# Attention and feed-forward of an AdaLN transformer layer: one block in place of two, head groups written out, the attention gate multiplied into w_out

### What does this kernel compute?

```python
sa, ca, ga, sb, cb, gb = split(silu(c) @ wmod)          # six rows of 512
ga = (2 * (ga >= 0) - 1) * maximum(abs(ga), 0.25)       # gb likewise
h = layernorm(x) * (1 + ca) + sa
q, k, v = heads(h @ w_qkv + b_qkv)
y = softmax(causal(q @ k.T * 32 ** -0.5)) @ v
x = x + ga * (y @ w_out + b_out)
h = layernorm(x) * (1 + cb) + sb
gate, up = split(h @ dequant(gate_up).T)                # 2 x 1408
z = (silu(gate) * up) @ dequant(down).T
out = x + gb * z / sqrt(mean(z * z) + 1e-6)
```

### What does the change do?

`phase_b` and `phase_c` become one function and one block, with buffers at fixed addresses, many of them used first by attention and then by the feed-forward. The loop over two passes is written out as four groups with constant semaphore counts, and no units run behind the last group's. The gate is multiplied into `w_out` on GpSimd in the last group's steps, so that the product with the gate row after the out-projection is gone; the gate rows come by a small DRAM round trip in place of matmuls. The first chunk's y is loaded and its first two tiles are split during the last steps, and TensorE goes from the last sums to the first out-product; the normalization of the last chunk of heads moves into the feed-forward's first chunk. The low part of the down weights is loaded in three parts after attention's last step. At the end, square root, scaling and sum go row tile by row tile, and the last hidden tile and last sum go to VectorE.

```diff
-    ROUND = [(s, c, k) for s in range(2) for c in range(NC) for k in range(STEPS[c])]
-    TODO = [x for s in range(3) for c in range(NC) for x in units(s, c)][AHEAD:AHEAD + NMX]
+    ROUND = [(g, c, k) for g in range(NG) for c in range(NC) for k in range(STEPS[c])]
+    UNIT = [x for g in range(NG) for c in range(NC) for x in units(g, c)]
...
+        first, end = (0, START[0, 3] - 3) if g == 0 else (START[g - 1, 3] - 2, START[g, 3] - 2)
...
+    WO_AT = {START[LAST, 1] + 2 * k: k for k in range(KT)}
+    BIAS_AT = START[LAST, 2] + 2
+    SPLIT_AT = {START[LAST, 3] - 1: 0, START[LAST, 3]: 1}
...
         @block.gpsimd
+            def gate_out_weights(k):
...
+                nc.gpsimd.tensor_tensor(wo_stage[:, k, :], wo_stage[:, k, :], gate_rows[:, 0, :], ALU.mult)\
+                  .then_inc(wo_split, 1)
...
+            pool.wait_ge(step_done, NG * NSTEP + NSTEP + PR)
+            pool.wait_ge(down_out, 16 * NG * DOWN_PIECES)
+            for (a, b), loaded in zip(LO_PARTS, lo_loaded):
+                pool.dma_start(w_dn_lo[:, a:b, :], io["w_dn_lo"].rearrange("p (t o) -> p t o", t=IT)[:, a:b, :])\
+                  .then_inc(loaded, 16)
...
         @block.scalar
+            nc.scalar.preload_act_table(ACT.Sqrt)
+            act.wait_ge(consts_c, 2)
+            deviation(0)
+            copy_out(LAST, NC - 1)
             act.wait_ge(scaled, 1)
-            deviation(0)
             for f in range(KT):
                 modulate(0, f)
...
-            root(NC - 1)
+                act.wait_ge(rows_squared, (NC - 1) * TC + t + 1)
+                nc.scalar.activation(rms[:, 0, t:t + 1], sq[:, t:t + 1], ACT.Sqrt, bias=eps[:, 1:2],
+                                     scale=DOWN_SCALE ** 2 / D).then_inc(rms_done, 1)
...
         @block.vector
-            def gate_product(i, t):
-                nc.vector.tensor_tensor(prod[:, t % 2, :], front_bank(i, t)[:, :], gate_rows[:, 0, :], ALU.mult)\
             def residual(i, t):
-                nc.vector.tensor_tensor(row_tile(i, t), row_tile(i, t), prod[:, t % 2, :], ALU.add)\
+                nc.vector.tensor_tensor(row_tile(i, t), row_tile(i, t), front_bank(i, t)[:, :], ALU.add)\
...
+                    if first and 1 <= o <= KT:
+                        normalize_heads(LAST, NC - 1, o - 1)
...
+            hidden_last(NC - 1, IT - 1)
+            rows_last(NC - 1)
...
         @block.tensor
-            with pe.Fori(0, NG // 2) as u:
-                round_(u)
...
+            for at, (g, c, k) in enumerate(ROUND):
+                todo = PLAN[at]
+                cut = [len(todo) * n // 4 for n in range(5)]
+                scores(g, c, k, (0, 1))
+                maxima(todo[cut[0]:cut[1]])
+                if at:
+                    values_product(at - 1)
+                maxima(todo[cut[1]:cut[2]])
+                scores(g, c, k, (2, 3))
+                maxima(todo[cut[2]:cut[3]])
...
+            values_product(len(ROUND) - 1)
+            sums(len(ROUND) - 1)
             for t in range(TC):
-                products(0, t)
+                out_product(0, t)
             for f in range(KT):
                 transposes(0, f)
```

More of the change, by code:

```diff
@@ L458, in phase_b, with units @@
     NSTEP = sum(STEPS)
-    ROUND = [(s, c, k) for s in range(2) for c in range(NC) for k in range(STEPS[c])]
[L461 to L471, removed]
+    ROUND = [(g, c, k) for g in range(NG) for c in range(NC) for k in range(STEPS[c])]
+    START = {(g, c): ROUND.index((g, c, 0)) for g in range(NG) for c in range(NC)}
+    LAST = NG - 1
+    def units(g, c):
+        return [(g, c, t, j, b) for t in range(TC) for j in range(HG) for b in range(c + 1)]
+    UNIT = [x for g in range(NG) for c in range(NC) for x in units(g, c)]
     AHEAD = 44
-    BEFORE = (units(0, 0) + units(0, 1))[:AHEAD]
-    TODO = [x for s in range(3) for c in range(NC) for x in units(s, c)][AHEAD:AHEAD + NMX]
     PLAN = [[] for _ in ROUND]
     ROWS_AT = [[] for _ in ROUND]
-    for s, first, end in ((0, 0, START[0, 3] - 3), (1, START[0, 3] - 3, START[1, 3] - 2),
-                          (2, START[1, 3] - 2, len(ROUND) - 2)):
-        todo = [x for x in TODO if x[0] == s]
+    for g in range(NG):
+        todo = [x for x in UNIT[AHEAD:] if x[0] == g]
+        first, end = (0, START[0, 3] - 3) if g == 0 else (START[g - 1, 3] - 2, START[g, 3] - 2)
         for n, x in enumerate(todo):
@@ L485, in phase_b @@
                 ROWS_AT[at + 1].append(x[:2])
-                assert s == 2 or at + 1 < START[x[:2]]
+                assert at + 1 < START[x[:2]]
     ROW_ORDER = [(0, 0)] + [x for at in ROWS_AT for x in at]
[L489 to L494, removed]
-    PIECES_AT = [[] for _ in ROUND]
[L496 to L501, removed]
+    assert UNIT[len(units(0, 0)) - 1] == units(0, 0)[-1]
+    PIECE_ORDER = [(2 * u + s, p) for u in range(NG // 2)
+                   for s, p in sorted(((s, p) for s in range(2) for p in range(PIECES)),
+                                      key=lambda x: x[1] < PIECES - DOWN_PIECES)]
+    NPIECE = len(PIECE_ORDER)
+    PIECES_AT = [[] for _ in ROUND]
+    for n in range(NPIECE // 2):
+        PIECES_AT[START[0, 3] + 5 * n if n < 8 else START[1, 3] + 4 * (n - 8)].append(n)
+        PIECES_AT[START[2, 0] + 2 + 7 * n // 2].append(NPIECE // 2 + n)
+    GATES_AT = START[1, 0]
+    WO_AT = {START[LAST, 1] + 2 * k: k for k in range(KT)}
+    BIAS_AT = START[LAST, 2] + 2
+    SPLIT_AT = {START[LAST, 3] - 1: 0, START[LAST, 3]: 1}
     MX0 = 1000
@@ L515, in phase_b, with d_place, sb @@
+    def d_place(o, s, k):
+        return (o * (KT - 1) + k - 1) * 2 + s
+    LO_PARTS = ((0, 2), (2, 5), (5, IT))
+    HOME = 18432
     with ExitStack() as ctx:
-        def sb(name, shape, dt=F32):
-            return ctx.enter_context(nc.sbuf_tensor(name, shape, dt))
+        def sb(name, offset, shape, dt=F32):
+            return nc.alloc_sbuf_tensor_at(name, shape, dt, offset=HOME + offset)
         def sem(name):
             return ctx.enter_context(nc.semaphore(name))
-        q_st = [sb(f"q_st{s}", [P, HG, S], F16) for s in range(2)]
@@ L524, in phase_b @@
[L524 to L543, removed]
@@ new lines, in attention_and_feed_forward @@
+        y_lo = sb("y_lo", 169984, [P, 2, KT, P], F32R)
+        h_hi = sb("h_hi_c", 174336, [P, KT, C], F16)
+        h_lo = sb("h_lo_c", 178432, [P, KT, C], F16)
+        w_dn_lo = sb("w_dn_lo_sb", 69632, [P, IT, D], F32R)
+        ht = sb("ht_c", 92160, [P, KT, C])
+        gu = sb("gu", 100352, [P, 2, 2, C])
+        h1 = sb("h1", 108544, [P, 2, C])
+        h1_hi = sb("h1_hi", 112640, [P, HB, C], F32R)
+        h1_lo = sb("h1_lo", 118784, [P, HB, C], F32R)
+        squares = sb("squares", 124928, [P, D])
@@ new lines, in attention_and_feed_forward, with banks @@
+        w_gu = w_gu_all[:, :].rearrange("p (k n) -> p k n", k=KT)
+        w_dn = w_dn_all[:, :].rearrange("p (t o) -> p t o", t=IT)
+        sc_gu = sc[:, :].rearrange("p (o k) -> p o k", k=KT)
+        ident = keep["ident"]
+        def banks(*names):
+            with ExitStack() as stack:
+                return [stack.enter_context(nc.psum_tensor(name, [P, C], F32)) for name in names]
+        *heads_ps, y_ps, sum_ps = banks("mx_ps0", "mx_ps1", "mx_ps2", "sc_ps0", "sc_ps1", "sc_ps2", "y_ps", "sum_ps")
@@ L582, in phase_b @@
         decoded = sem("decoded")
[L583 to L628, removed]
@@ L1149, in _ @@
         def _(sp):
+            sp.dma_start(shift[:, :], io["shifts"]).then_inc(shift_loaded, 16)
+            for cols, loaded in ((slice(0, C), first_loaded[0]), (slice(C, 2 * C), first_loaded[1]),
+                                 (slice(2 * C, S), rest_loaded)):
+                for stack, tile, parts in ((k_st[0], KT, (0, 1, 0)), (q_st[0], 0, (0, 0, 1))):
+                    for n, part in enumerate(parts):
+                        sp.dma_start(stack[n * HD:(n + 1) * HD, :, cols],
+                                     io["qk_parts"][tile, part].rearrange("(j d) s -> d j s", j=HG)[:, :, cols])\
+                          .then_inc(loaded, 16)
+                if loaded is first_loaded[1]:
+                    for s in range(2):
+                        sp.dma_start(k_st[s][ROWM:ROWM + 1, :, :], io["minus_unit"]).then_inc(units_loaded, 16)
@@ new lines, in _, with load @@
+            sp.wait_ge(gates_sent, 16)
+            sp.dma_start(gate_rows[:, :, :].rearrange("p g d -> p (g d)"),
+                         io["gate_row"].rearrange("g d -> (g d)").partition_broadcast(P)).then_inc(gates_loaded, 16)
+            def load(g):
+                s = g % 2
+                progress = max(0, g - 1) * NSTEP + NSTEP + PR
+                for n, part in enumerate((0, 1, 0)):
+                    sp.wait_ge(step_done, progress + 2 * PACE * n)
+                    sp.dma_start(k_st[s][n * HD:(n + 1) * HD, :, :],
+                                 io["qk_parts"][g + KT, part].rearrange("(j d) s -> d j s", j=HG))\
+                      .then_inc(k_loaded[s], 16)
+                    part = (0, 0, 1)[n]
```

(256 more changed lines are left out.)

636 lines of the change are left out of this document (221 added, 415 removed).

### What does the profiler show before the change?

One profiled execution on the slowest core, in us unless ns is written; L12 is line 12 of the kernel. 1 busy time (PEld: TensorE's weight loads), 2 busy tenths in 40 slices (PEclk: granted clock), 3 DMA queues, 4 the chain that ended last, 5 costly groups with the idle time before them and its releaser, 6 DMA issues. The chain is left out here.

```text
span 1193.8 us, 32593 instructions
## 1 busy us (share of the span) xinstructions
PE 1051.0 (88%) x12440; PEld 588.5 (49%) x12440; DVE 884.9 (74%) x1522; ACT 559.7 (47%) x1054; POOL 254.9 (21%) x247
## 2 busy tenths in 40 slices
PE   3999958999998999899999999756999889899896
PEld 2888843445454444444445444343554455455353
DVE  6656548997879875699779886547778787877864
ACT  4221202556666567555665657504244334514542
POOL 0000003000331111000232011111423623533444
PEclk8999986999999999899999999968999999999998
DMA  8333357330225310231114411052001101100000
GB/s 306 116 124 124 103 172 162 84 82 3 72 63 117 86 36 15 79 82 47 41 52 104 120 35 36 2 185 71 1 1 36 72 1 36 70 0 0 18 18 35
DMA packets 47687, 83.77 MB, mean 70 GB/s; under 512 B 3634, under 2 KB 24626, under 8 KB 47410
## 3 DMA queue, kind: packets, MB, share of 16 engines
q1 hardware_dynamic: 38612, 53.80, 15.4%
q0 software_dynamic: 5328, 21.11, 5.8%
q10 hardware_dynamic: 3600, 6.82, 1.8%
HBM read 57.86 MB, written 23.86 MB: 68 GB/s over the span
## 5 line engine op out<-in xcount | busy, mean ns | idle before, releaser
L822 DVE TENSOR_REDUCE max_part<-mx_ps 128x1 f32<-128x512 f32 (+3 forms) x684 | 386.5, 601 | 116.2 <-PE mx_ps L884 61.9
L773 ACT ACTIVATE prob<-sc_ps 128x512 f32<-128x512 f32 (+3 forms) x640 | 306.3, 535 | 198.9 <-PE sc_ps L951 116.0
L884 PE MATMUL mx_ps<-k_st,q_st 96*32 96x512 f16 (+3 forms) x2736 | 256.1, 359 | 31.6 <-DVE max_part L822 16.5
L1413 DVE SCALAR_TENSOR_TENSOR gu<-d_ps,sc,gu 128x512 f32<-128x512 f32 x264 | 191.0, 748 | 66.7 <-PE d_ps L1547 63.2
L951 PE MATMUL sc_ps<-q_st,k_st 97*32 97x512 f16 (+3 forms) x2560 | 196.4, 351 | 14.2 <-ACT q_st L750 5.6
L884 PEld LDWEIGHTS mx_ps<-k_st,q_st 96*32 96x32 f16 x2736 | 82.7, 96 | 172.3 <-DVE max_part L822 105.9
L973 PE MATMUL y_ps<-prob,v_g 128*32 128x512 f32 (+3 forms) x1280 | 151.7, 529 | 2.9 <-ACT y L762 2.3
L985 PE MATMUL sum_ps<-prob,ones 128*32 128x512 f32 (+3 forms) x1280 | 149.4, 528 | 0.0
L1262 ACT ACTIVATE gu<-a_ps,sc 128x512 f32<-128x512 f32 x88 | 60.6, 689 | 159.9 <-PE a_ps L1547 133.3
L1546 PE MATMUL d_ps<-h_hi_c,w_gu 128*128 128x512 f16 x264 | 102.7, 389 | 22.8 <-DVE gu L1413 21.7
L951 PEld LDWEIGHTS sc_ps<-q_st,k_st 97*32 97x32 f16 x2560 | 74.2, 97 | 75.8 <-ACT prob L773 24.6
(11 more groups left out here) (149 smaller groups left out, 1526.3 us busy)
## 6 DMA issues: line engine op xcount, KB each, us to landing
packed<-in_packed POOLq DMA_DIRECT2D x24, 352.0 KB, 3.9
qk_parts<-qs SPq DMA_DIRECT2D x32, 256.0 KB, 2.2
mod_w<-in_wmod ACTq DMA_DIRECT2D x6, 1024.0 KB, 7.9
k_st<-qk_parts SPq DMA_DIRECT2D x12, 512.0 KB, 5.0
q_st<-qk_parts SPq DMA_DIRECT2D x12, 512.0 KB, 5.0
v_g<-v_rows SPq DMA_DIRECT2D x5, 1024.0 KB, 5.5
v_rows<-vf SPq DMA_DIRECT2D x16, 256.0 KB, 2.0
y_cols<-y POOLq DMA_DIRECT2D x16, 256.0 KB, 2.7
```

The costliest lines, as they stand in the source:

```text
L773: nc.scalar.activation(prob[:, at % PR, j, lo(c, k):C], sc_ps[entry[0] % BR][:, lo(c, k):C], ACT.Exp).then_inc(prob_ready, 1)
L822: nc.vector.reduce_max(max_part[:, t * HG + j, b:b + 1], mx_ps[mx_bank[0] % XR][:, 0:bank_width(c, t, b)], X).then_inc(mx_free, 1)
L884: last = nc.tensor.matmul(mx_ps[bank][strip, 0:w], q_st[s % 2][0:ROWM, j, q0 + n * HD:q0 + (n + 1) * HD], k_st[s % 2][0:ROWM, j, b * C:b * ...
L1413: nc.vector.scalar_tensor_tensor(out=gu[:, o % 2, s, :], in0=d_ps[n % DB][:, :], scalar=sc_gu[:, s * IT + o, k:k + 1], in1=gu[:, o % 2, s, :],
```

### How long did it take before?

| | us |
|---|---|
| median of 3 runs | 1196.99 |
| profiled execution, its own time | 1195.35 |
| its span in the profile | 1193.8 |
| TensorE busy (88% of the span) | 1051.0 |
| VectorE busy (74%) | 884.9 |
| ScalarE busy (47%) | 559.7 |
| GpSimd busy (21%) | 254.9 |
| TensorE busy in 745 to 760 us, end of attention | 15.00 of 15 |
| TensorE busy in 770 to 800 us, between the blocks | 11.8 of 30, granted clock 0.62 to 0.70 |
| TensorE busy in 830 to 930 us, feed-forward | 92.60 of 100 |

### What was expected?

The prediction took TensorE to bound both halves, so only its standstill or unused work could pay. Savings of 30, 8, 5 and perhaps 4 us summed to 47 us, giving 1150 us, range 1138 to 1163.

### Did it help?

The kernel now needs 4.2% less time.

The kernel after takes 1145.14 us (median of 4 runs, 1144.68 to 1146.82) against 1196.64 us for the kernel before on the same chip: ratio 0.9575, 95% interval 0.9558 to 0.9591.

The account below looks back on a forecast made before the run.

Parts of the forecast that it names:

- The seam: From attention's last matmul to the first group sum: 51 us shrinks to about 21 us, saving 30 us.
- The clock: In the seam's out-products: 2.8 us each at full clock, where the first of before took 5.50 us at 0.66.
- The unread units: Loop's last pass: 44 maxima units for a group that does not follow, about 0.2 us each; 8 us counted as saved.
- The tail: From TensorE's end at 1180.65 us to 1193.8: table load leaves, GpSimd sums overlap squares, last sum on VectorE; 5 us saved.
- The dropped gate products and the registers of the loop: Last term, work removed by the change: perhaps 4 us saved.
- the sum of 47 us: Total predicted saving: seam 30, unread units 8, tail 5, gate products and loop registers perhaps 4 us.
- The strongest way to end slower: Attention written out: TensorE waits 0.35 us in each of 160 steps, 56 us, time 1206 us; chance of slower 0.03.

### Why was the prediction right?

The forecast was 1150 us with a range of 1138 to 1163; measured were 1145.14 us. The main cause of the gain is the one that was named: TensorE no longer stands still between attention and feed-forward. The seam fell from 49.4 to 19.2 us in the trace, 30.2 of the 50.7 us, and with the old order put back alone (last heads normalized and sent, block ended, y loaded and split before the first product) the kernel took 1164.67 us, 19.5 us of the 51.5 us given back.

Point by point:

- The seam was forecast to save 30 us: 51 us before, and after it four products at full clock (11 us) and the path behind the last of them (9.7 us). The trace shows 30.2 us saved, the four products at 11.1 us and the path behind them at 8.0. The start of the feed-forward was read from the chain of waits, which enters it 1.7 us after its first group sum; the step from 51 to 21 us was really one from 49.4 to 19.2, and the slip stands on both sides. Of the 30.2 us, 20.8 are the order of the work, by the kernel with the old order put back: there TensorE stands still for 19.5 us (5.3 for copying and normalizing the heads, 2.9 until their y has landed, 4.9 until GpSimd's queue has ended the block, 5.1 until y is loaded, 1.3 for the split), and its first product is 1.4 us slower. The other 9.4 are the lighter work in the seam (no gate product, fewer loads beside y, a better clock), of which no share was measured by itself.
- The clock was counted only in the first product, 2.8 in place of 5.50 us, and read as 0.66, which is the mean of 30 us; the product itself ran at 0.50. With y loaded late alone, TensorE idled for 6.4 us, the product took 5.46 us again, and the kernel 1153.00 us. So the time of a standstill has to be counted together with the slow matmuls behind it.
- The unread units were forecast at 8 us. The last chunk of attention fell by 8.7 us, and with 44 units put back the kernel took 1153.06 us, 7.9 us more. Dividing by four, because four row strips run side by side, was right: the matmul durations in the profile overlap.
- The tail is one term that was sized too large: 5 us forecast. It was counted from TensorE's end, put at 1180.65 us; that is where the chain leaves TensorE, whose last matmul ended at 1182.7. From the first square of the last rows to the end the trace shows 2.1 us saved, and 1.1 us lie ahead of that: from the last group sum of gate and up to the first square it took 5.3 us before, and 4.1 with the last hidden tile on VectorE. What the term left out is the end of the program: after the last output had landed, GpSimd's queue held it for 2.3 us, against 0.2 before. In the kernel with the old seam put back, whose last rows are done in the same way, it held it for 0.2 us, and the tail was 8.9 us in place of 11.0. The last sum on VectorE took 1.69 us in place of some 0.65, because GpSimd was adding at the same time, but the end of the kernel did not hang on it.
- The dropped gate products and the registers of the loop were put at 4 us, which was too small: attention from the end of group 0 to its last chunk lost 5.8 us, and the feed-forward 2.8 us beside the 1.1 of the last hidden tile. That the tail's miss and this one point opposite ways is luck, and brought the sum of 47 us nearer to the measured one.
- In attention, TensorE's waits without a releaser are gone (6.1 us, 3.7 of them in one piece where the loop's second pass began). Its waits together are nearly the same, though, 23.7 us before and 23.3 after, since those for VectorE's row maxima rose from 11.3 to 18.0. The gain lies in its busy time, 343.2 against 337.8 us; before, the granted clock was 0.50 for 6.7 us behind the loop's turn. What share the loop has in the 5.8 us stays open.
- In the feed-forward the gain lies in the second and third chunk, where VectorE also works on the next chunk's rows. It no longer makes the gate product there, and the residual no longer stands right ahead of a group sum: TensorE's wait for that sum fell from 1.4 to 0.3 us in the second chunk and from 1.2 to 0.3 in the third. Over the whole feed-forward the waits for group sums are the same (21.7 and 21.9 us), so that a total hides it. This is read from the traces; no kernel with the gate product alone put back was run. In the first chunk nothing was gained, since the last heads are normalized there now: without that, in the kernel with the old seam, the feed-forward was 1.0 us shorter.

The strongest way to end slower, an attention whose written-out steps make TensorE wait, did not come about: up to the end of group 0 the two traces differ by 0.1 us.

### What carries over to other kernels?

Between two blocks look at the bounding engine alone, from its last matmul to its first: whatever of that stretch needs only data that was ready earlier belongs ahead of the last work, and whatever nobody waits for belongs behind the first. Ask of a fully busy stretch whether somebody reads its results; the wrap-around of a loop that prepares its next pass is the place to look. Read the first instruction of a stage from the engine's timeline, since the chain of waits may enter the stage later. Where the engine named as releaser had long been done, look at all instructions of that line: here it was GpSimd's queue that held the end of a block and the end of the program.

### What did the runs show of the hardware?

The end of a block cost more than the wait for its slowest engine. With two blocks, y was sent at 759.77 us and landed 2.6 us later; then a DRAIN instruction ran in GpSimd's queue for 4.63 us (4.96 in the kernel before), and the next block's first instruction came at 767.50 us. In the kernels with one block the same instruction ended the program: 4.9 us behind GpSimd's last sum, and 2.3 us behind the landing of the last output (1.5 us in one run). In the two-block kernel and in the kernel before, the DRAIN at the program's end was over within 0.4 us of GpSimd's last sum, and the program waited 0.2 us. GpSimd's long ones end the blocks in which it had sent attention's loads and stores; what makes them long no run here shows.

TensorE's granted clock fell to its lower level, 0.50 or 1.2 GHz, in a standstill of 19.5 us, and in one of 6.4 us it fell as well: the next product took 5.46 us instead of 2.94, at 0.50. The Trainium skill, "TensorE: Matmul & The Clock Gate", section "Part 1: The HAM clock gate", says that the lower clock is the default and that activity releases it; the traces agree, with 0.50 in the idle window and 1.00 where the products followed the last sums at once.

One sum of 128 x 512 on VectorE, with both inputs in SBUF, took 1.69 us beside GpSimd's sums and 0.65 us (half of 1.29) without them; it ended 0.54 us after GpSimd's last one (1134.26 + 3.71 = 1137.97, and 1138.51). The Trainium skill, "SBUF — State Buffer", section "SBUF: two separate sides", says that a VectorE operation with two SBUF inputs and a GpSimd operation that reads SBUF lock each other out of a shared port for a whole instruction. The two timelines agree with that.
